# Moving the key transposes and the shift-row read by a place in the second attention

## What was changed

Two edits. The slot table runs unit T in slot 2, between the scores of slot 2 and the first `values` of the new batch, where before it ran in slot 1 in front of the last `values` of the old batch. ScalarE's part of unit T follows its slot, and VectorE's part was in slot 2 already. In slot 10 ScalarE reads the shift row (unit R) between its two exponentials, where before it read it behind the second.

```diff
--- before.py
+++ after.py
@@ -1815,7 +1815,7 @@
 MASKED = -1e30
 
 PREP1 = ["T"] + [f"M{m}" for m in range(QT)] + ["R"]
-SLOTS1 = {0: ([], []), 1: (["T"], []), 2: ([], []), 3: ([], ["M0"]), 4: ([], ["M1"]),
+SLOTS1 = {0: ([], []), 1: ([], []), 2: (["T"], []), 3: ([], ["M0"]), 4: ([], ["M1"]),
           5: ([], ["M2"]), 6: ([], ["M3"]), 7: ([], ["M4"]), 8: ([], ["M5"]), 9: ([], ["M6"]),
           10: ([], ["R"]), 11: ([], ["OT"])}
 LAG1 = 2
@@ -2155,13 +2155,13 @@
                             a.wait_ge(lo_done, n - 1)
                         a.activation(k.probs[j % 2][0:CH1, :, :].rearrange("p h c -> p (h c)"), src, ACT.Exp,
                                      bias=bias, scale=SCALE1 / (UP * UP)).then_inc(p_done, 1)
-                        for name in each_unit(part, odd, j, ("T",)):
+                        for name in each_unit(part, odd, j, ("T", "R")):
                             unit(part, pair, odd, name, turns.number(part, pair, (odd, name)), batch)
                         if not (part == "first" and odd == 0 and j < 3):
                             wait_alone(k, a, pv_done, n - 2)
                         a.activation(k.probs_hi[j % 3][:, :], src, ACT.Exp,
                                      bias=bias, scale=SCALE1 / (UP * UP)).then_inc(hi_done, 1)
-                        for name in each_unit(part, odd, j, ("OT", "R")):
+                        for name in each_unit(part, odd, j, ("OT",)):
                             unit(part, pair, odd, name, turns.number(part, pair, (odd, name)), batch)
                         if j == SPLIT_HI and not (part == "last" and odd):
                             split_rows(1 - odd)
```

## The program it belongs to

```python
q = (text_hidden @ Wq).reshape(B, T_text, 16, 128).transpose(0, 2, 1, 3)
k = (vision_tokens @ Wk).reshape(B, T_vis, 8, 128).transpose(0, 2, 1, 3)
v = (vision_tokens @ Wv).reshape(B, T_vis, 8, 128).transpose(0, 2, 1, 3)
k = jnp.repeat(k, 2, axis=1)
v = jnp.repeat(v, 2, axis=1)
scores = jnp.einsum('bhtd,bhsd->bhts', q, k) / scale
scores = jnp.where(mask, scores, -jnp.inf)
attn = jax.nn.softmax(scores, axis=-1)
out = jnp.einsum('bhts,bhsd->bhtd', attn, v)
x = x + jnp.tanh(g_xattn[1]) * (out.transpose(0, 2, 1, 3).reshape(B, T_text, 2048) @ Wo)
```

## The kernel as it stood

| | |
|---|---|
| time, median of 3 (lowest to highest) | 3253.91 us (3249.71 to 3256.12) |
| profiled execution, its own time / its span | 3251.75 us / 3250.0 us |
| second attention's middle stretch, 1930 to 2600 us | TensorE busy 639.10 of 670 us, VectorE 542.86, ScalarE 460.78, GpSimd 376.49, granted clock 0.99 |
| `probs` L2156 and `probs_hi` L2162, mean of one | 1042 and 1027 ns, x384 each |
| `shifted` L2203, mean of one | 1087 ns, x384 |
| rows turned by unit T, `ctx_hi` L2131, median of one | 1401 ns |

### Its profile

The page is one execution under the profiler, slowest core; times in us unless marked ns, Lnnn a source line. Parts: engine busy times, 40 slices in busy tenths (PEclk is TensorE's granted clock), DMA queues, the critical chain, the costliest instruction groups (busy, mean ns, idle before and its releaser), DMA issues. The chain is left out here.

```text
span 3250.0 us, 88342 instructions
## 1 busy us (share of the span) xinstructions
PE 2869.8 (88%) x34660; PEld 2067.2 (64%) x34660; DVE 2343.4 (72%) x3387; ACT 2126.3 (65%) x2836; POOL 1286.1 (40%) x731
## 2 busy tenths in 40 slices
PE   5899999999999999964549899999999999999839
PEld 3466666666666666643334677777777777777729
DVE  4666666666666666649875788888878888888646
ACT  4577777777777777733334676666666666667626
POOL 2222222222222222225530555555555555555522
PEclk8899999999999999976769999999999999999969
DMA  4333333332333333230014211111111111111054
GB/s 109 72 79 79 79 79 80 78 78 73 77 78 79 80 79 79 70 107 1 0 32 181 77 53 52 51 51 51 51 51 44 51 51 51 51 52 45 1 183 138
DMA packets 138107, 225.50 MB, mean 69 GB/s; under 512 B 22593, under 2 KB 98914, under 8 KB 136421
## 3 DMA queue, kind: packets, MB, share of 16 engines
q1 hardware_dynamic: 134885, 214.10, 23.2%
q0 software_dynamic: 2528, 5.05, 0.5%
q10 hardware_dynamic: 288, 0.69, 0.1%
HBM read 117.78 MB, written 22.27 MB: 43 GB/s over the span
## 5 line engine op out<-in xcount | busy, mean ns | idle before, releaser
L2343 POOL TENSOR_TENSOR probs_lo<-probs,probs_hi 125x896 f16<-125x896 f32 x384 | 734.9, 1914 | 659.1 <-ACT probs_hi L2162 659.1
L2156 ACT ACTIVATE probs<-shifted,mask_bias 125x896 f32<-125x896 f32 x384 | 400.1, 1042 | 404.5 <-DVE shifted L2203 375.7
L1067 DVE TENSOR_REDUCE maxima<-psum 112x1 f32<-112x496 f32 (+1 forms) x1024 | 510.0, 544 | 169.9 <-PE psum L846 166.4
L1174 POOL TENSOR_TENSOR kc<-kc,krs 128x1536 f32<-128x1536 f32 x64 | 220.4, 3444 | 735.3 <-ACT krs L1004 735.3
L2267 DVE CUSTOM_DVE_ANT_0 masked<-psum,bias_row 128x1500 bf16<-128x1500 f32 x224 | 385.3, 1720 | 169.2 <-PE psum L2011 160.8
L2058 PE MATMUL psum<-rows_hi,probs_hi 125*128 125x129 f16 x2688 | 478.3, 221 | 19.4 <-DVE rows_all L2211 8.4
L2062 PE MATMUL psum<-rows_hi,probs_lo 125*128 125x129 f16 x2688 | 477.1, 221 | 0.0
L2060 PE MATMUL psum<-rows_lo,probs_hi 125*128 125x128 f16 x2688 | 476.3, 220 | 0.0
L2203 DVE TENSOR_TENSOR shifted<-psum,shift 125x896 f32<-125x896 f32 x384 | 417.5, 1087 | 47.2 <-PE psum L2043 45.5
L1020 ACT ACTIVATE probs<-psum 124x896 f32<-124x896 f32 x384 | 355.2, 925 | 134.4 <-PE psum L832 134.4
L2162 ACT ACTIVATE probs_hi<-shifted,mask_bias 125x896 f16<-125x896 f32 x384 | 394.3, 1027 | 0.0
(11 more groups left out here) (401 smaller groups left out, 5685.4 us busy)
## 6 DMA issues: line engine op xcount, KB each, us to landing
key_stack<-key_hi SPq DMA_DIRECT2D x512, 96.0 KB
key_stack<-key_lo SPq DMA_DIRECT2D x256, 96.0 KB
rows<-in_ctx_dram SPq DMA_DIRECT2D x32, 750.0 KB
bias_row<-bias_scratch SPq DMA_DIRECT2D x32, 750.0 KB, 4.0
rows_raw<-in_ctx_dram SPq DMA_DIRECT2D x96, 248.0 KB
w<-in_L_ffn_w_dram SPq DMA_DIRECT2D x16, 1024.0 KB, 9.2
q_hi_scratch<-q_stage_hi SPq DMA_DIRECT2D x4, 1792.0 KB, 5.7
q_lo_scratch<-q_stage_lo SPq DMA_DIRECT2D x4, 1792.0 KB, 10.5
```

The lines of the kernel that those rows point to most:

```text
L1067: last = v.tensor_reduce(k.maxima[:, m, c:c + 1], k.bank(maxima_bank(m, b), (0, TT), hi - lo, lo), AX.X, ALU.max)
L2156: a.activation(k.probs[j % 2][0:CH1, :, :].rearrange("p h c -> p (h c)"), src, ACT.Exp, bias=bias, scale=SCALE1 / (UP * UP)).then_inc(p_do ...
L2343: g.tensor_tensor(k.probs_lo[j % 3][:, :], k.probs[j % 2][0:CH1, :, :].rearrange("p h c -> p (h c)"), k.probs_hi[j % 3][:, :], ALU.subtrac ...
```

## On the chip

The kernel now needs 1.4% more time.

| | before | after |
|---|---|---|
| time, median | 3253.67 us | 3298.26 us (3296.13 to 3304.6) |
| ratio, 95% interval | | 1.0141 (1.0128 to 1.0155) |
| profiled execution, its own time / its span | 3251.75 / 3250.0 us | 3298.75 / 3297.0 us |
| from the first to the last subtraction (L2203) of the second attention | 1289.2 us | 1333.0 us |

What follows compares the result with a forecast made beforehand. In the second attention TensorE was taken as busiest, waiting for VectorE at the turn of a batch. 16 times 0.7 us, with zero for the shift row, gave 11 us more, 3265 us; expected 3264 us, range 3248 to 3280.

Steps and rivals of the forecast that it cites:

- Unit T in slot 2 frees the wait for the old sums: Second attention, slots 2 to 4: sums copied 1.3 us sooner, M0 later; loss 0.5 us even, 0.2 odd batch, 11 us in all.
- The shift row's read delays `probs_hi` by about 1 us: Slot 10: product due two slots later, where TensorE waits for VectorE anyway; counted zero.
- The two edits' costs add up: Second attention: unstated assumption; 11 us for unit T's move and zero for the shift row made the whole loss.
- Strongest other side: Slot 2: early copy and covered wait kept, 16 times 0.8 us saved, 3241 us; chance of over 0.2% faster 0.17.

## Review

### Why the prediction was wrong

The main cause of the measured 44.6 us is a collision of VectorE and GpSimd at the turn of the batch, where slots 10 and 11 of one batch are followed by slots 0 and 1 of the next. GpSimd's `probs_lo` of slot 10 (1.9 us) and VectorE's `rows_lo` (1.75 us), which splits the next rows and also falls there, both with two inputs from SBUF, don't run at once: the second to start is held, and its duration grows. Before, GpSimd was first and VectorE paid 1.1 us, of which TensorE felt 0.48. The read of the shift row between the exponentials delays GpSimd by 1.1 us, so VectorE is first, GpSimd's instruction lasts 3.1 us, and TensorE mostly waits 1.97 us in an even turn (slots 10 and 11 in an even batch) and 1.49 in an odd one. With `rows_lo` replaced by an equally long instruction with one SBUF input, moving the shift row's read alone cost 1.0 us (3240.09 against 3239.13) instead of 20.4 (3274.39 against 3254.02), and the whole change 12.0 us (3251.16 against 3239.13) instead of 44.6.

The Trainium skill, "SBUF — State Buffer", section "Who interferes with whom", says that a VectorE instruction with two SBUF inputs contends with a GpSimd instruction that reads SBUF. The same page of the Trainium skill, section "Summary: rules for kernel authors", says that the second of such a pair to issue is blocked until the first finishes. Its section "Who interferes with whom" also says that a `tensor_reduce` on trn2 never contends. All three agree with this case, in an even turn, `rows_lo` or its replacement named first: 2.94 and 1.89 us when GpSimd was first, 1.75 and 3.13 when VectorE was, 1.74 and 1.89 with the reduce.

Step by step:

- *Unit T in slot 2 frees the wait for the old sums, but makes M0, the first unit of maxima, wait for a chain that now runs whole; 11 us lost.* This held. TensorE's wait for `rows_all` went, VectorE waits 2.5 us for `ctx_hi` and TensorE 0.7 us for `ctx_lo`. The stretch from slot 1 to slot 4 grew by 9.6 us, or 0.3 us a batch, and the edit alone cost 8.0 us. It was put at 0.5 us for an even batch and 0.2 for an odd one; with the edit alone they grew by 0.33 and 0.23.
- *The shift row's read delays `probs_hi` by about 1 us, but its product is due two slots later, and TensorE waits for VectorE there anyway; zero.* This step failed. The 1 us was right (1.1 measured), and for 1.1 us the zero would have been nearly right too: in an even turn before, TensorE took up slot 10's product 0.84 us behind the end of `probs_lo` and then waited 0.48 us for VectorE, and without the collision the read cost 1.0 us in all. What was missed is that `probs_lo` itself grows. The sign of it was a `rows_lo` of 2.83 us on 1536 columns, while `ctx_lo`, on 1500 columns, took 1.71: the excess was the rest of GpSimd's 1.9 us seen from the other side. Moved by 1.1 us the pair changes order and `probs_lo` ends 2.4 us later, more than the 0.84 us of slack and the 0.48 us of wait could hide. Alone this edit cost 20.4 us.
- *The two edits' costs add up.* Assumed without being said. Alone they cost 20.4 and 8.0 us, together 44.6. In the profiled executions, 13 of these 16 us are seen in the second attention, and 9.4 of them lie in the seven turns, of 31, in which TensorE's clock fell to half with both edits and not before. With the read's move alone it fell in one of them. The lost clock, (1 - granted clock) times the length, is 15.4 us against 5.1 with the read's move alone. A further 1.9 us lie in the other even turns, where TensorE's wait is mostly 1.97 us with both edits and 1.79 with the read's move alone. This goes along with the same collision in small: `rsum`, a VectorE instruction on 7 columns ahead of `rows_lo`, overlapped `probs_lo` of slot 9 and took 0.74 us in an even turn of the kernel after and 0.55 in one with the read's move alone, and `probs_lo` of slot 10 lasts 0.19 us longer there (3.13 against 2.94). With both edits in and `rows_lo` replaced as above, 3 to 4 of the 16 us were left. That the longer wait brings the fall of the clock is read from these traces and wasn't tried by itself: with the read's move alone the clock fell behind one of three waits of 2.00 to 2.06 us. The 3 us between the profiled executions and the medians aren't assigned.
- *Strongest other side, 3241 us, because M0 doesn't hold TensorE.* Didn't occur; M0 does hold it: 18.2 us of waiting in 25 batches of the kernel after.

The range of 3248 to 3280 us would have held either edit alone (3274.39 and 3262.05 us), and was missed by both together.

### What to carry to other kernels

Before moving work by a microsecond, look for instructions that last longer than their kin with as many elements: a VectorE instruction with two SBUF inputs beside a busy GpSimd hides a wait in its duration, which no list of waits shows. Such a pair has a first and a second, and a small delay decides which of the two pays (here GpSimd's lead was 0.57 us in an even turn and 0.96 at most, and the delay 1.1) and whether that one stands on the way of the busiest engine. Slack read from a trace holds only while this order does. And freeing a wait by moving a unit later is worth only as much as the unit's own chain can spare: the copy of the sums came earlier, and the maxima behind it came later.

### What the runs showed of the hardware

- The held instruction isn't slowed in part but stopped: `probs_lo` went from 1.89 to 2.94 us with the shift row's read moved alone and to 3.13 with both edits (an even turn), and in both it ended 1.74 us behind the end of `rows_lo`, which took its plain 1.75. The other way round, before, `rows_lo` ended 1.61 us behind the end of `probs_lo`, however long it had been at work.
- A VectorE instruction of the same kind with one of its inputs in PSUM isn't held: `ctx_lo` (`scalar_tensor_tensor`, 1500 columns) overlapped a `probs_lo` in all 31 batches of the loop before, and took 1.71 us each time.
- A tiny instruction is held too: `rsum`, 128 partitions of seven columns, lasted 0.16 us at its shortest and 0.74 us in an even turn of the kernel after, where it ended within 0.03 us of the `probs_lo` that was at work when it started.
- After a wait of about 2 us TensorE's granted clock could fall from 1.00 to 0.50 (1.2 GHz), 0.3 to 1.4 us into the next work, and came back after 3.4 us. In the kernel after it did so in 7 of the 15 turns with a wait of 1.96 to 2.07 us, and in none of the 15 with 1.49 to 1.62 us. With the read's move alone it did so in one of three turns with 2.00 to 2.06 us, and in none of the 12 with 1.78 to 1.81.
